# The calls of a six-layer attention and feed-forward kernel in another order on all engines

## The chip, the cores and the metric

The kernel runs on one core of a Trainium2 chip. The metric is the device time of one execution in microseconds (us). The core's engines each work through a queue of their own, in the order in which the program issues: TensorE (PE; matmuls, their weight loads are shown as PEld), VectorE (DVE), ScalarE (ACT), GpSimd (POOL) and SyncE (SP, which here issues most DMAs). Semaphores order work between engines.

## The reference

There are 4 batches of 1024 tokens with 128 features. `xn` is the layer-normalised input.

```
xn = layernorm(x)
s = xn
for i in range(6):
    n1 = layernorm(s, ln1_w[i], ln1_b[i])
    q, k, v = n1 @ wq[i], n1 @ wk[i], n1 @ wv[i]        # 8 heads of 16
    context = einsum('bhnd,bhne->bhde', softmax(k, axis=-2), v)
    s = einsum('bhnd,bhde->bhne', softmax(q, axis=-1), context) @ wo[i] + bo[i] + s
    n2 = layernorm(s, ln2_w[i], ln2_b[i])
    h = n2 @ w1[i]                                       # 512 hidden features
    s = where(h >= 0, h, 0.01 * h) @ w2[i] + s
top1 = argmax(xn @ router_w.T + router_b)                # one of 8 experts
y = (xn @ expert_w[top1].T + expert_b[top1]) * softmax weight of top1
out = x + s * silu(y)
```

## The kernel before, in words

One batch in one layer is an **item**; there are 24, numbered n = 4 * layer + batch. Each item passes through an attention part and a feed-forward part, and the parts of several items run at once. Every engine has one list of calls, written out by hand; nothing else sets the order. A call such as `hidden(n, i)` issues a few instructions, with the waits that they need ahead of them.

The list of an engine has three pieces: the calls up to slot 9, written out one by one; `slot(s)`, repeated for s = 10 to 23; and a written-out end. In slot s the engines work on attention of items s - 2 and s - 1 and on feed-forward of items s - 4 and s - 3.

The chain of an item n, with the engine of each call:

- `statistics1` (DVE), `deviations1` (POOL, with a power that gives 1/deviation; its last result is `shift`), `norm1` (ACT), `blocks_of_norm1` (DVE, a transpose in blocks), `feature_major1` (SP: a store to DRAM and four loads back, which end the transpose), `attention_input` (ACT, writes `xnT`). The first four items go through PE instead (`first_items_by_feature`), and DVE normalises half of them (`first_norm1_half`).
- `keys`, `queries` (PE); `key_maxima`, `query_maxima` (DVE); `exp_keys`, `exp_queries` (ACT); `keys_by_token` (PE, then ACT); `key_sums` (PE), `scale_key_sums` (DVE, writes `gT`), `context` (PE), `mask_context` (DVE), `mixing` (PE), `finish_mix` (DVE); `query_sums`, `sum_reciprocals` (DVE), `scale_queries` (POOL, writes `qsm`), `queries_by_feature` (PE, then ACT, which writes `qsmT`); `attention` (PE), `add_attention` (DVE).
- `statistics2` (DVE), `deviations2` (POOL), `norm2` (ACT), `blocks_of_norm2` (DVE), `feature_major2` (SP), `hidden_input` (ACT), `low_part` (POOL, writes `xn_lo`). The last item goes through PE instead (`norm2_by_feature`), and DVE normalises half of it (`last_norm2_half`).
- Eight chunks i: `hidden(n, i)` (PE, three matmuls of 512 columns: the first product is split in a high and a low part), `slope` (ACT), `leaky` (DVE), `output(n, i)` (PE). After four chunks `add_y` (DVE) adds their sum. `hidden(n, i)` waits until `leaky(n, i - 2)` has freed its half of `psH`:

```
wait(pe, "hid_ready", NF * n + i - 1)
```

`stage_w1` (DVE) and `split_w1` (POOL) prepare the weights of `hidden` for each layer. Item n of batch b starts when `add_y(n - 4, 1)` is done.

The experts run beside this. Tokens are sorted by expert into 40 tiles (`route` to `rows_of_tokens` on DVE, `move_rows` on POOL: an indirect DMA for each 128 tokens; scatters in slots 6 to 9). In slots 11 to 20 one group of four tiles is done: SP loads it with its experts' weights (`load_group`), `rows_by_feature` (DVE) transposes it, `apply_expert` (PE), `expert_bias` (DVE), and SP stores it and loads the next group once `expert_bias` is done. From slot 21 `move_rows` gathers the results back, `weigh` (POOL) scales them by the router's weight, `silu` (ACT) and `gated` (DVE) follow, then `add_input` (POOL) and the stores of the output.

Ahead of all that PE transposes a constant 64 times (`warm_up`), as soon as POOL has made the identity matrix.

## Time and profile before

| what | value |
|---|---|
| runs, median (lowest to highest) | 590.68 us (588.86 to 591.29), 3 runs |
| span of the profiled execution, first to last instruction | 588.1 us |
| instructions in the span | 12233 |
| PE busy | 574.6 us, 98% |
| DVE, ACT, POOL busy | 488.7 us, 434.7 us, 326.8 us |
| granted TensorE clock, mean | 1.000 |

The profile shows the span of the profiled execution; it gives no time beside it, so the span stands for it, and the three runs lie 0.7 to 3.2 us above. A busy PE is not a PE at its peak: the ends of its matmuls are modelled, and a matmul overlaps the next one. A row of the timeline merges equal instructions that follow each other; its count is behind the x.

### The profile page before, as it was taken

Reading aid. Unit: us, or ns where it says so; the run is one execution under the profiler, and the core shown is the slowest. Engines: PE = TensorE matmul, PEld = TensorE weight load, DVE = VectorE, ACT = ScalarE, POOL = GpSimd, SP = SyncE. Lnnn points to the kernel's source line nnn. Section 1 sums busy time; section 2 is a strip of 40 time slices with the busy share of each in tenths; the row PEclk is TensorE's granted clock in tenths of the full one; section 3 lists DMA queues with packets and bytes.
Section 4 is the critical chain, followed back from the end, with each engine's and each line's share of the span. In section 5 each row is a group of like instructions: output and inputs, shape, how many; then the busy total and the mean of one; then the engine's idle time right before and its main releaser. Section 6 shows DMA issues by size and latency. Waiting matters only on the chain.

```text
span 588.1 us, 12233 instructions
## 1 busy us (share of the span) xinstructions
PE 574.6 (98%) x4157; PEld 512.2 (87%) x4157; DVE 488.7 (83%) x831; ACT 434.7 (74%) x764; POOL 326.8 (56%) x396
## 2 busy tenths in 40 slices
PE   7999999999999999999999999999999999999997
PEld 7899888888978989889889898898898898888887
DVE  4887898979878888889889888888898788788675
ACT  2679595875876877868868768768778687687762
POOL 6897145656853863441451542433524767877663
PEclk9999999999999999999999999999999999999999
DMA  8409242323323344445444435445452442432202
GB/s 268 120 12 327 75 161 82 128 91 124 130 86 118 104 130 144 120 132 164 124 136 156 128 127 164 110 154 151 113 164 68 120 148 83 126 130 62 79 37 108
DMA packets 75374, 73.57 MB, mean 125 GB/s; under 512 B 27312, under 2 KB 65584, under 8 KB 75312
## 3 DMA queue, kind: packets, MB, share of 16 engines
q1 hardware_dynamic: 72688, 68.51, 37.1%
q0 software_dynamic: 2048, 4.20, 2.4%
q8 instruction: 33, 0.54, 0.4%
q14 instruction: 29, 0.24, 0.1%
q10 hardware_dynamic: 576, 0.09, 0.1%
HBM read 40.26 MB, written 32.51 MB: 124 GB/s over the span
## 4 chain that ended last, share of the span: by engine, by line
PE 75%; POOL 8%; issue 5%; DVE 4%; DMA 3%; ACT 3%; SPq 1%; another core or an unknown queue 0%; ACTq 0%; DVEq 0%; POOLq 0%
PE psY L538 24%; PE psH L432 6%; PE psT L580 6%; PE psH L433 6%; PE psH L434 6%; PE psS L612 6%; PE psM L592 6%; PE psT L427 5%; PE psT L646 5%; PE psS L481 2%; POOL gate L2130 1%; POOL qsm L2176 1%; DMA turned<-through 1%; POOL gate L2111 1%; POOL rstd L2079 1%
## 5 line engine op out<-in xcount | busy, mean ns | idle before, releaser
L538 PE MATMUL psY<-w_all,hid 128*128 128x128 f32 x1504 | 183.4, 275 | 1.5 <-DVE hid L1599 0.8
L538 PEld LDWEIGHTS psY<-w_all,hid 128*128 128x128 f32 x1504 | 177.0, 192 | 4.9 <-issue 2.3
L1599 DVE TENSOR_TENSOR hid<-psH,hsl 128x512 f32<-128x512 f32 x191 | 126.9, 678 | 17.5 <-ACT hsl L990 16.3
L990 ACT ACTIVATE hsl<-psH 128x512 f32<-128x512 f32 x191 | 108.1, 591 | 36.4 <-PE psH L434 32.7
L2176 POOL TENSOR_TENSOR qsm<-qe,qrec 128x1024 f32<-128x1024 f32 x24 | 46.5, 1938 | 107.9 <-DVE qrec L1675 107.9
L2154 POOL TENSOR_TENSOR xn_lo<-xn,xn_hi 128x512 fp32r<-128x512 f32 x48 | 60.7, 1285 | 66.7 <-ACT xn_hi L1062 65.2
L432 PE MATMUL psH<-xn_hi,w_hi 128*128 128x512 f32 x191 | 85.7, 449 | 1.0 <-DVE hid L1599 1.0
L1028 ACT ACTIVATE xh<-X,shift,rstd 128x128 f32<-128x128 f32 x188 | 77.0, 483 | 7.5 <-POOL shift L2083 7.2
L433 PE MATMUL psH<-xn_hi,w_lo 128*128 128x512 f32 x191 | 75.6, 396 | 0.0
L434 PE MATMUL psH<-xn_lo,w_hi 128*128 128x512 f32 x191 | 75.3, 394 | 0.0
L2079 POOL TENSOR_TENSOR rstd<-veps,minus_half 128x8 f32<-128x8 f32 x44 | 73.3, 1666 | 0.0
L1016 ACT ACTIVATE xh<-X,shift,rstd 128x128 f32<-128x128 f32 x160 | 64.1, 488 | 3.7 <-issue 2.6
L1357 DVE BATCH_NORM_STATS2 st<-X 128x6 f32<-128x256 f32 x176 | 64.2, 419 | 1.1
L1044 ACT ACTIVATE xnT<-turned,lnp 128x1024 f32<-128x1024 f32 x20 | 24.9, 1243 | 45.0 <-DMA turned<-through 45.0
L592 PEld LDWEIGHTS psM<-wq_all,xnT 128*128 128x128 f32 x384 | 46.2, 192 | 7.8 <-issue 7.7
L580 PE MATMUL psT<-xnT,wk_all 128*128 128x512 f32 x96 | 45.9, 601 | 1.5 <-ACT xnT L1044 0.7
L612 PE MATMUL psS<-expkT,xh 128*128 128x128 f32 x384 | 47.2, 276 | 0.0
L592 PE MATMUL psM<-wq_all,xnT 128*128 128x128 f32 x384 | 46.8, 275 | 0.0
L612 PEld LDWEIGHTS psS<-expkT,xh 128*128 128x128 f32 x384 | 44.9, 192 | 1.3 <-ACT expkT L1077 0.9
L1650 DVE TENSOR_REDUCE negkmax<-psT 128x1 f32<-128x1024 f32 x24 | 29.3, 1222 | 19.3 <-PE psT L580 19.3
L646 PEld LDWEIGHTS psT<-mix,qsmT 128*128 128x128 f32 x352 | 41.2, 192 | 4.6 <-issue 3.7
L432 PEld LDWEIGHTS psH<-xn_hi,w_hi 128*128 128x128 f32 x191 | 36.2, 189 | 9.6 <-DVE hid L1599 2.5
(163 smaller groups left out, 997.5 us busy)
## 6 DMA issues: line engine op xcount, KB each, us to landing
through<-turn SPq DMA_DIRECT2D x22, 512.0 KB
turn<-through SPq DMA_DIRECT2D x88, 128.0 KB
through<-blocks SPq DMA_DIRECT2D x20, 512.0 KB
turned<-through SPq DMA_DIRECT2D x80, 128.0 KB
wb<-expert_rows SPq DMA_DIRECT2D x40, 128.0 KB, 2.0
sorted_x<-blocks SPq DMA_DIRECT2D x5, 512.0 KB, 5.5
xs_xsT<-sorted_x SPq DMA_DIRECT2D x40, 64.0 KB, 2.4
sorted_y<-ys SPq DMA_DIRECT2D x10, 256.0 KB, 2.4
```

The source lines that it names most:

```text
L432: nc.tensor.matmul(dst, hi_w, hi_x, start=True, stop=False)
L433: nc.tensor.matmul(dst, lo_w, hi_x, start=False, stop=False)
L434: return nc.tensor.matmul(dst, hi_w, lo_x, start=False, stop=True)
L538: last = nc.tensor.matmul(tile(psY, t), tile(hid[:, c, :], t), w2_all[:, n // NBATCH, c, :], start=(c == 0 and t == 0), stop=(c == NC - 1) ...
L580: last = nc.tensor.matmul(psT[:, h * HALF:(h + 1) * HALF], wk_all[:, n // NBATCH, :], xnT[:, h * HALF:(h + 1) * HALF], start=True, stop=True)
L592: last = nc.tensor.matmul(tile(psM, t), tile(xnT, t), wq_all[:, n // NBATCH, :], start=True, stop=True)
L612: last = nc.tensor.matmul(psS[:, 0:D], tile(xh1[:, n % 2, :], t), tile(expkT, t), start=(t == 0), stop=(t == NT - 1))
L646: last = nc.tensor.matmul(tile(attention_bank(n), t), tile(qsmT, t), mix[:, :], start=True, stop=True)
L990: nc.scalar.activation(hsl[:, i % 2, :], psH[:, i % 2, :], ACT.Copy, scale=SLOPE) \
L1028: last = nc.scalar.activation(tile(xh2, t), xb(X, n % NBATCH, t * P, P), ACT.Identity, bias=shift[:, 1, t:t + 1], scale=rstd[:, 1, t:t + 1])
L1599: nc.vector.tensor_tensor(hid[:, i % NC, :], psH[:, i % 2, :], hsl[:, i % 2, :], ALU.max) \
L2079: nc.gpsimd.tensor_tensor(rstd[:, norm, :], veps[:, norm, :], minus_half[:, :], ALU.pow) \
```

## The change

Every engine's list is written anew. The instructions are the same, but for one wait of PE in `last_hidden_chunk`. In the new `slot(s)` the loop begins at another place of the cycle on each engine, so that the conditions in it (`s > 10` and the like) leave out calls in the first or last pass, and the pieces that were left out stand in the written-out parts. The diff, cut to the places that the text speaks of (the repeated slot of DVE, two pieces of PE's list, the starts of ACT and DVE, POOL's slot and end, and the one new wait):

```diff
@@ SP: three more slots written out; slot(s) works two slots ahead
-                groups(s)
-                feature_major2(s - 2)
-                feature_major1(s)
+                if s < 23 and s + 1 < 23:
+                    groups(s + 2)
+                if s < 23 and s + 1 < 23:
+                    feature_major2(s)
+                if s < 23 and s + 1 < 23:
+                    feature_major1(s + 2)
@@ PE, last_hidden_chunk
                 n = ITEMS - 1
+                pe.wait_ge(sig("xn2_lo_ready"), 2 * ITEMS)
                 pe.wait_ge(sig("attn_done"), ITEMS)
@@ PE, written out
             hidden(3, 2)
-            value_bias(5)
-            attention(4)
+            queries(5)
             hidden(3, 3)
-            output_bias(5)
+            keys_by_token(5)
+            hidden(3, 4)
             output(3, 0)
-            hidden(3, 4)
-            keys(5)
-            queries(5)
+            key_sums(5)
             output(3, 1)
-            keys_by_token(5)
+            hidden(3, 5)
             output(3, 2)
             output(3, 3)
...
             hidden(5, 0)
             hidden(5, 1)
+            keys(7)
+            queries(7)
             hidden(5, 2)
-            keys(7)
             hidden(5, 3)
-            queries(7)
+            keys_by_token(7)
             output(5, 0)
@@ ACT, start
+            act.dma_start(rwT[:, :], router_wT).then_inc(sig("router_loaded"), 16)
             act.dma_start(lnp[:, :, :], ln_params).then_inc(sig("param_loaded"), 16)
-            act.dma_start(bias[:, 0, :], bo[0:1].broadcast_to([P, D])).then_inc(sig("bo_loaded"), 16)
             norm1(0, 0)
...
             feature_major(0, 0)
             act.dma_start(rb_bc[:, :], router_b.rearrange("(a e) -> a e", a=1).broadcast_to([P, E])) \
                 .then_inc(sig("router_loaded"), 16)
-            norm1(1, 1)
+            act.dma_start(bias[:, 0, :], bo[0:1].broadcast_to([P, D])).then_inc(sig("bo_loaded"), 16)
@@ DVE, start
             input_statistics(0)
+            nc.vector.memset(eighths[:, :], 1.0 / H).then_inc(sig("ones_ready"), 1)
             nc.vector.memset(ones256[:, :], 1.0)
+            first_norm1_half(0)
             input_statistics(1)
-            first_norm1_half(0)
-            nc.vector.memset(eighths[:, :], 1.0 / H).then_inc(sig("ones_ready"), 1)
@@ POOL, start
-            earlier_tokens()
+            heads()
             identity()
@@ POOL, slot(s)
-                move_rows(s, 0)
-                move_rows(s, 1)
-                if s % NBATCH == 3 and s < ITEMS:
-                    split_w1(s // NBATCH)
-                low_part(s - 3, 0)
-                low_part(s - 3, 1)
-                deviations2(s - 2)
-                move_rows(s, 2)
-                move_rows(s, 3)
-                deviations1(s)
-                scale_queries(s - 1)
-                if s == ITEMS - 1:
-                    weigh(0)
+                if s < 23:
+                    move_rows(s + 1, 1)
+                if s > 10 and s - 1 < 23:
+                    low_part(s - 3, 1)
+                if s > 10 and s - 1 == ITEMS - 1:
+                    weigh(0)
+                scale_queries(s - 1)
+                if s < 23:
+                    low_part(s - 2, 0)
+                if s < 23 and (s + 1) % NBATCH == 3 and s + 1 < ITEMS:
+                    split_w1((s + 1) // NBATCH)
+                if s < 23:
+                    deviations2(s - 1)
+                if s > 10:
+                    move_rows(s - 1, 3)
+                if s < 23:
+                    deviations1(s + 1)
+                if s < 23 and s + 1 < 23:
+                    move_rows(s + 2, 0)
+                if s < 23:
+                    move_rows(s + 1, 2)
```

PE's slot changes little: `apply_expert` moves ahead of `output(s - 4, 4)` to `(s - 4, 7)`, `output(s - 3, 3)` ahead of `context(s - 1)`, and `queries_by_feature(s - 1)` ahead of `mixing(s - 1)`. Line numbers behind the diff are higher by 9 or 10 on PE, 58 on DVE and 104 on POOL.

Three places in the order of instructions. The first is on PE in the written-out part, from `attention(6)` (the row that writes `psT` from `mix` and `qsmT`) on; three rows that write `psH` are one `hidden` chunk, here chunks 0, 1, ... of item 5. Before:

```order
L646 MATMUL psT<-mix,qsmT 128x128 x8
L432 MATMUL psH<-xn_hi,w_hi 128x512
L433 MATMUL psH<-xn_hi,w_lo 128x512
L434 MATMUL psH<-xn_lo,w_hi 128x512
L432 MATMUL psH<-xn_hi,w_hi 128x512
L433 MATMUL psH<-xn_hi,w_lo 128x512
L434 MATMUL psH<-xn_lo,w_hi 128x512
L432 MATMUL psH<-xn_hi,w_hi 128x512
L433 MATMUL psH<-xn_hi,w_lo 128x512
L434 MATMUL psH<-xn_lo,w_hi 128x512
L580 MATMUL psT<-xnT,wk_all 128x512 x2
```

Now, in the changed kernel:

```order
L656 MATMUL psT<-mix,qsmT 128x128 x8
L441 MATMUL psH<-xn_hi,w_hi 128x512
L442 MATMUL psH<-xn_hi,w_lo 128x512
L443 MATMUL psH<-xn_lo,w_hi 128x512
L441 MATMUL psH<-xn_hi,w_hi 128x512
L442 MATMUL psH<-xn_hi,w_lo 128x512
L443 MATMUL psH<-xn_lo,w_hi 128x512
L590 MATMUL psT<-xnT,wk_all 128x512 x2
L602 MATMUL psM<-wq_all,xnT 128x128 x8
L441 MATMUL psH<-xn_hi,w_hi 128x512
L442 MATMUL psH<-xn_hi,w_lo 128x512
L443 MATMUL psH<-xn_lo,w_hi 128x512
```

`keys(7)` and `queries(7)` have moved between the second and the third chunk, which waits for `leaky` of the first.

The second place is on DVE in a repeated slot with an expert, from `scale_key_sums` (`gT`) to the transposed group of the expert (`xs_xsT`, `rows_by_feature`); `hid` is `leaky`, `ctxT` is `mask_context`, `blocks` is `blocks_of_norm1`, `mix` is `finish_mix`, `X<-X,psY` is `add_y`. Before:

```order
L1683 TENSOR_SCALAR gT<-psS,lnp 128x128
L1675 RECIPROCAL qrec<-qsum 128x64
L1677 RECIPROCAL krec<-ksum 128x1
L1599 TENSOR_TENSOR hid<-psH,hsl 128x512
L1692 TENSOR_TENSOR ctxT<-psS,head_mask 128x128
L1634 STREAM_TRANSPOSE blocks<-xh 128x1024
L1599 TENSOR_TENSOR hid<-psH,hsl 128x512
L1703 SCALAR_TENSOR_TENSOR mix<-psS,krec,bias 128x128
L1599 TENSOR_TENSOR hid<-psH,hsl 128x512
L1544 TENSOR_TENSOR X<-X,psY 128x512
L1520 STREAM_TRANSPOSE xs_xsT<-xs_xsT 128x512
```

Now, in the changed kernel, from the two `leaky` ahead of `query_sums` (`qsum`) on:

```order
L1657 TENSOR_TENSOR hid<-psH,hsl 128x512 x2
L1726 TENSOR_REDUCE qsum<-qe 128x64
L1733 RECIPROCAL qrec<-qsum 128x64
L1735 RECIPROCAL krec<-ksum 128x1
L1741 TENSOR_SCALAR gT<-psS,lnp 128x128
L1578 STREAM_TRANSPOSE xs_xsT<-xs_xsT 128x512
L1750 TENSOR_TENSOR ctxT<-psS,head_mask 128x128
L1692 STREAM_TRANSPOSE blocks<-xh 128x1024
L1657 TENSOR_TENSOR hid<-psH,hsl 128x512 x2
L1602 TENSOR_TENSOR X<-X,psY 128x512
L1761 SCALAR_TENSOR_TENSOR mix<-psS,krec,bias 128x128
```

`rows_by_feature` stands ahead of `mask_context` and `blocks_of_norm1`, and `finish_mix` behind two `leaky` and `add_y`. In the same slot `expert_bias` has moved from ahead of `statistics1(s, 1)` to behind it and `leaky(s - 3, 0)`.

The third place is the end of POOL's list. `gate<-gate,top_weight` is `weigh`, the four rows `veps` to `shift` are `deviations2(23)`, `xn_lo` is `low_part` (of items 22 and 23), `xraw` is `add_input` and `add_last_input`. Before:

```order
L2154 TENSOR_TENSOR xn_lo<-xn,xn_hi 128x512 x2
L2139 TENSOR_TENSOR gate<-gate,top_weight 128x1024
L2074 TENSOR_SCALAR veps<-st 128x8
L2076 TENSOR_SCALAR negmean<-st 128x8
L2079 TENSOR_TENSOR rstd<-veps,minus_half 128x8
L2083 TENSOR_TENSOR shift<-negmean,rstd 128x8
L2196 TENSOR_TENSOR xraw<-xraw,gate 128x1024
L2154 TENSOR_TENSOR xn_lo<-xn,xn_hi 128x512 x2
```

Now, in the changed kernel:

```order
L2258 TENSOR_TENSOR xn_lo<-xn,xn_hi 128x512
L2178 TENSOR_SCALAR veps<-st 128x8
L2180 TENSOR_SCALAR negmean<-st 128x8
L2183 TENSOR_TENSOR rstd<-veps,minus_half 128x8
L2187 TENSOR_TENSOR shift<-negmean,rstd 128x8
L2258 TENSOR_TENSOR xn_lo<-xn,xn_hi 128x512
L2243 TENSOR_TENSOR gate<-gate,top_weight 128x1024
L2234 DMA gate<-sorted_y,row_index 128x128 x2
L2258 TENSOR_TENSOR xn_lo<-xn,xn_hi 128x512
L2300 TENSOR_TENSOR xraw<-xraw,gate 128x1024
L2258 TENSOR_TENSOR xn_lo<-xn,xn_hi 128x512
L2243 TENSOR_TENSOR gate<-gate,top_weight 128x1024
```

`deviations2(23)` stands behind one `low_part` alone, the first `add_input` and the last `weigh` behind `low_part` of item 23.

## Rows read from the trace of the kernel before

**Rows 1.** Stages: from:to, length, busy us of PE, PEld, DVE, ACT, POOL (instructions).

```profile
0.00:12.23 12.23, 9.08 (x66) 9.03 (x67) 5.04 (x20) 2.93 (x5) 6.58 (x17) 1.00 0.78 264
...
51.00:226.00 175.00, 170.98 (x1208) 149.64 (x1207) 147.47 (x258) 131.78 (x241) 102.41 (x117) 1.00 0.36 120
226.00:443.90 217.90, 217.90 (x1601) 196.82 (x1600) 190.42 (x310) 168.40 (x297) 89.32 (x108) 1.00 0.47 138
443.90:536.90 93.00, 92.02 (x657) 80.89 (x657) 75.57 (x120) 72.61 (x131) 65.26 (x74) 1.00 0.36 113
536.90:584.70 47.80, 46.48 (x327) 41.20 (x325) 36.00 (x55) 30.62 (x49) 30.33 (x22) 1.00 0.19 70
```

**Rows 2.** Timeline of PE: start, length, what, [idle before <- releaser].

```profile
52.18 0.49 PE L620 MATMUL psS<-gT,wv_all 128*128 128x128 f32 x2
...
129.55 1.06 PE L538 MATMUL psY<-w_all,hid 128*128 128x128 f32 x8
131.39 1.16 PE L538 MATMUL psY<-w_all,hid 128*128 128x128 f32 x8 [0.79 <-DVE hid L1599]
...
168.32 0.50 PE L432 MATMUL psH<-xn_hi,w_hi 128*128 128x512 f32 x1 [0.79 <-DVE hid L1599]
...
219.26 1.09 PE L427 MATMUL psT<-ident,expk 128*128 128x128 f32 x8 [0.38 <-ACT expk L1069]
...
559.75 0.28 PE L538 MATMUL psY<-w_all,hid 128*128 128x128 f32 x1
```

**Rows 3.** Timeline of PE, `keys` in slots 14 and 15, and 22 and 23.

```profile
306.24 1.88 PE L580 MATMUL psT<-xnT,wk_all 128*128 128x512 f32 x4
...
329.20 1.88 PE L580 MATMUL psT<-xnT,wk_all 128*128 128x512 f32 x4
...
489.50 1.98 PE L580 MATMUL psT<-xnT,wk_all 128*128 128x512 f32 x4 [0.23 <-ACT xnT L1044]
...
512.42 1.98 PE L580 MATMUL psT<-xnT,wk_all 128*128 128x512 f32 x4 [0.16 <-ACT xnT L1044]
```

**Rows 4.** Timelines of POOL and DVE at the start.

```profile
8.31 0.20 POOL L2094 TENSOR_TENSOR both_shift<-negmean,both_rstd 128x8 f32<-128x8 f32 x1
...
10.98 1.10 DVE L1380 TENSOR_SCALAR xh<-xraw,both_rstd,both_shift 128x128 f32<-128x128 f32 x4
```

**Rows 5.** DMA issues: what, queue, count, KB each, median us to landing.

```profile
wb<-expert_rows SPq DMA_DIRECT2D x40, 128.0 KB, 2.0
...
bias<-in_bo_dram ACTq DMA_DIRECT2D x1, 64.0 KB, 5.9
```

**Rows 6.** Timelines of DVE, SP and ACT in a repeated slot with an expert.

```profile
305.04 0.69 DVE L1526 TENSOR_TENSOR ys<-psS,wb 128x512 f32<-128x512 f32 x1 [0.21 <-PE psS L481]
...
309.08 3.69 SPq L312 DMA_DIRECT2D wb<-expert_rows  x4
...
315.79 0.35 DVE L1683 TENSOR_SCALAR gT<-psS,lnp 128x128 f32<-128x128 f32 x1 [0.32 <-PE psS L612]
...
317.33 1.24 DVE L1634 STREAM_TRANSPOSE blocks<-xh 128x1024 f32<-128x1024 f32 x1
...
320.51 0.70 DVE L1520 STREAM_TRANSPOSE xs_xsT<-xs_xsT 128x512 f32<-128x512 f32 x1
...
326.61 1.24 ACT L1044 ACTIVATE xnT<-turned,lnp 128x1024 f32<-128x1024 f32 x1 [2.10 <-DMA turned<-through]
```

**Rows 7.** Timelines of POOL and DVE in a late slot.

```profile
498.29 0.20 POOL L2083 TENSOR_TENSOR shift<-negmean,rstd 128x8 f32<-128x8 f32 x1
...
501.80 1.25 DVE L1634 STREAM_TRANSPOSE blocks<-xh 128x1024 f32<-128x1024 f32 x1 [1.01 <-ACT xh L1016]
```

**Rows 8.** Timelines of POOL, DVE and PE at the end.

```profile
556.93 1.90 POOL L2139 TENSOR_TENSOR gate<-gate,top_weight 128x1024 f32<-128x1024 f32 x1
...
562.00 2.57 DVE L1391 TENSOR_SCALAR xh<-X,rstd,shift 128x128 f32<-128x128 f32 x4
...
564.67 1.07 PE L427 MATMUL psM<-ident,xh 128*128 128x128 f32 x8 [0.76 <-issue]
```

More of the change, by code:

```diff
@@ L817, in _ @@
+            output(4, 4)
             mixing(6)
[L818 to L823 removed]
             output(4, 5)
@@ new lines, in slot @@
+                if s > 10:
+                    statistics2(s - 3)
+                if s > 10:
+                    add_y(s - 5, 1)
+                if s > 10:
+                    statistics1(s - 1, 1)
+                if s > 10:
+                    leaky(s - 4, 0)
+                if s > 10 and group_of(s - 1) is not None:
+                    expert_bias(group_of(s - 1))
+                if s > 10:
+                    key_maxima(s - 2)
+                if s > 10:
+                    leaky(s - 4, 1)
@@ L1951, in slot @@
[L1951 to L1964 removed]
+                if s > 10:
+                    mask_context(s - 2)
@@ L1966, in _ @@
+                if s > 10:
+                    blocks_of_norm1(s - 1)
+                if s > 10:
+                    leaky(s - 4, 4)
+                if s > 10:
+                    leaky(s - 4, 5)
+                add_y(s - 4, 0)
             for s in range(10, 24):
                 slot(s)
+            finish_mix(21)
+            leaky(19, 6)
+            stage_w1(23 // NBATCH)
+            statistics1(23, 0)
+            add_attention(21)
+            leaky(19, 7)
+            statistics2(21)
@@ new lines, in _ @@
+            add_y(19, 1)
+            statistics1(23, 1)
+            leaky(20, 0)
+            key_maxima(22)
+            leaky(20, 1)
+            query_maxima(22)
+            leaky(20, 2)
+            blocks_of_norm2(21)
+            leaky(20, 3)
+            query_sums(22)
+            scale_key_sums(22)
+            sum_reciprocals(22)
+            blocks_of_norm1(23)
+            mask_context(22)
+            leaky(20, 4)
+            leaky(20, 5)
+            finish_mix(22)
+            leaky(20, 6)
```

832 lines of the change are left out of this document (445 added, 387 removed).

## Prediction

> **What bounds the kernel now.** I read the sums of stages first. TensorE (PE) has work in 217.9 of the 217.9 us between 226 and 443.9 us [rows 1]: there the engine's own queue sets the time, and an order that keeps its instructions the same can take nothing out. What can be saved lies in the other stages: by idle time 4.0 us between 51 and 226, 1.0 between 443.9 and 536.9, 1.3 between 536.9 and 584.7, and the 12.2 us before the first useful matmul, in which PE is busy 9.1 us, nearly all of it warm-up [rows 1].
>
> Then I read PE's timeline, because idle time tells too little. The trace shows each f32 matmul as two pieces and draws a piece of 128 columns 0.28 us long, yet eight pieces (one `output` chunk) take 1.06 us: a next one starts (1.06 - 0.28) / 7 = 0.111 us after the one before. At 131.39 the view shows 0.79 us idle; eight pieces that need 0.89 held the place for 131.39 - 129.55 = 1.84, so 0.95 were lost [rows 2]. Up to 0.28 - 0.11 = 0.17 us of each wait hide in the drawn ends, and short waits hide altogether. Read from start to start, the stretch 51 to 226 loses about 10 us in some forty places, the first at 52.18 and the last of size at 219.26 (0.38 shown, 0.54 lost) [rows 2].
>
> The starts of `keys` give the length of a slot. With an expert group it is 329.20 - 306.24 = 22.96; late, without one, 512.42 - 489.50 = 22.92 [rows 3], though the expert's eight pieces of 0.111, 0.89 us, are gone. So each late slot hides about 0.9 us of waits, of which the idle column tells a quarter.
>
> **The change part by part.** No instruction is added or taken away but for one wait of PE, in `last_hidden_chunk`; it asks for what `hidden(23, 4)` ahead of it has already waited for, and costs nothing. The pieces keep their 0.111 steps, so PE's work is fixed, and the sum is one of waits.
>
> *Start.* In the profile of before VectorE (DVE) begins its half of the first normalised item at 10.98, behind the statistics of item 1 [rows 4]; its input, `both_shift`, was there at 8.51 [rows 4]. Now it stands in front of them. At best PE's first useful matmul moves from 12.23 to the end of the warm-up, which starts later by the three head-mask instructions on POOL now ahead of the identity; I put the best at 0.7. Against it, the load of `bias` on ACT's queue is issued behind `feature_major(0, 0)`; it takes 5.9 us to land [rows 5], and DVE's `output_bias(0)` waits for it with `query_maxima(0)` queued behind, and PE's `key_sums(0)` behind that. Bounds: 0.7 won, 3 lost. Since PE has other transposes and logits queued there, I take 0.2 won.
>
> *Written-out slots.* The clearest of the forty places are of one kind. At 168.32 `hidden(5, 2)` waits 0.79 for DVE's `leaky(5, 0)` [rows 2]: PE has only `hidden(5, 1)` between. Now `keys(7)`, 1.88 us as such calls are drawn [rows 3], and the sixteen pieces of `queries(7)` stand between. At 131.39 `output(3, 3)` waits for a `leaky` that DVE runs behind its passes over item 5's queries and behind `blocks_of_norm1(6)`; now `queries(5)` comes ahead of `hidden(3, 3)`, no longer behind `hidden(3, 4)`, and `blocks_of_norm1(6)` behind that `leaky`. `attention(5)` gets `output(3, 4)` ahead of it; `attention(7)` gets nothing. Read in the same way over the whole stretch, more chunks have something of another item between them and their consumer. But DVE is busy 147.5 of 175 us there [rows 1], and what an order takes out here it can put in there. Bounds: 8 won (all but the small ones) and 1.5 lost. The two places named give 1.9 alone; I take 4.5 won, a little under the middle of 1.9 and 8, for DVE's load.
>
> *Repeated slots with an expert (ten).* Nothing can be won; the question is what is lost. Times here are after `keys(n)` = 306.24. DVE's `expert_bias` ended at 305.73, 0.5 before [rows 6]; it now stands behind one more `leaky`, about 1.5 after. The group's loads follow it: their issues ended at 312.77 and the last needs 2.0 to land [rows 5], some 8.7 after `expert_bias`; now about 10.2. `rows_by_feature`, 0.70 long [rows 6], which needs them, has moved up from behind `add_y` to a place ahead of `mask_context`, which DVE reaches at about 10.6 (`gT` ended at 316.14, 9.9, and one `leaky` more now precedes it [rows 6]). So there are 0.4 us of slack. Behind it `mask_context` waits for `context`, which PE now runs one `output` chunk, 0.9 us, later, so that `blocks_of_norm1` starts at 11.8 instead of 11.1 [rows 6]; its store queues on SP behind one that the later group loads have held up, by my estimate 0.4 more. In before `attention_input` ended at 327.85, 1.35 before the `keys` that wait for it [rows 3, 6]. About 1.1 of these are now spent. `finish_mix` too comes later, behind two `leaky` and an `add_y`, close to when `attention` needs it. What is late next is `keys`, and with it all of PE. Bounds: 0 and 13 (worked out under the rivals); I take 0.1 per slot, 1.0 lost.
>
> *Late slots.* With gathers on POOL, `shift` of the next item came at 498.49, 9.0 after `keys`, because four gathers stand ahead of `deviations1`, and `blocks_of_norm1` waited 1.0 for ACT [rows 3, 7]. Now two gathers or none stand there. But up to six then stand ahead of `low_part(n, 1)` and `scale_queries`, which can become the new wait. The most that can be won is 0.9 in each of three slots; bounds 2.5 won, 1 lost; I take 0.8 won.
>
> *End.* At 564.67 `norm2_by_feature(23)` waited 0.76, and up to 0.17 more in the drawn ends [rows 8]. Its input is late: `weigh(3)`, 1.90 us, stood ahead of `deviations2(23)`, and DVE's half took 2.57 for four operations that took 1.10 at the start [rows 4, 8]. Now `weigh(3)` comes behind the last `low_part`, and the `add_input` that ran beside DVE's half comes later too. So this wait goes. The chain of item 23's attention may keep the rest of the stage's 1.3 us of idle time: six gathers now stand ahead of its `scale_queries`. Bounds 2.3 won and 0; I take 1.3 won. The last 3.4 us behind PE's end stay.
>
> **The sum:** -0.2 - 4.5 + 1.0 - 0.8 - 1.3 = -5.8 on the span of 588.1, so 582.3. The runs shown have a median of 590.68, 2.6 above that span; the same difference gives 584.9.
>
> **Rivals.** (1) *More is won:* almost every written-out wait goes, the repeated slots lose nothing, and start, late slots and end win 0.5, 2 and 2: -12.5, 578.2. For it speaks that PE has work queued at each place. Against it stands DVE, at 84% in the stretch. (2) *The waits only move:* the written-out stretch wins nothing, since DVE's queue sets it: -1.3, 589.4, no change. For it speaks DVE's load. Against it stand places such as 168.32, where PE had ready work behind the waiting instruction [rows 2]. (3) *Slower:* `rows_by_feature` makes DVE's queue wait for the group's loads. If the whole 2.0 us by which `expert_bias` is later, and the 0.70 of `rows_by_feature` itself, reach `blocks_of_norm1`, `keys` comes 2.0 + 0.7 - 1.35 = 1.3 us late in each of ten slots: +13 in place of +1, so +6.2 and 596.9. It decides from 1.0 us per slot on. Against it speaks the slack of 0.4 us and that only 1.1 of the 1.35 is spent by my count. (4) *PE has room in its steps:* in the repeated slots weight loads are busy 196.8 of 217.9 us [rows 1]. If the order let matmuls follow by that measure, 21.1 us would go there alone, 569.6. Against it, the steps are the same 0.111 us in all parts of the trace, and the order changes none. Of this the Trainium skill (Perfetto Trace Analysis, Identifying the Most-Contended Engine) says that matmul busy time is a poor measure of the distance to the limit, and that weight-load busy time is a better one; by it PE would not be the limit in these slots, and by the rows it is.
>
> **How the numbers follow.** My forecast has a chance of 0.53, rival 1 has 0.10, rival 2 has 0.20, rival 3 has 0.15 and rival 4 has 0.02. About 0.5%, 3 us, is what a measurement of this kernel tells from no change: the three runs shown differ by 2.4. The forecast and rivals 1 and 4 are faster, 0.65; rival 2 is the same, 0.20; rival 3 is slower, 0.15. The forecast alone spans 581 to 588 by the bounds of its two largest terms. The range for 8 in 10 takes in rival 2 and half of rival 1: 579.5 to 590.5.
>
> **What would show it.** The start: PE's first transposes of `xh` before 12. The written-out slots: `hidden(5, 2)` without a wait on `leaky`, and idle time between 51 and 226 about half of 4.0 us. The repeated slots: starts of `keys` 22.95 to 23.1 apart, and DVE with little idle time ahead of `rows_by_feature`; 23.9 or more apart means rival 3. The late slots: a distance under 22.9, and if not, a wait on `qsm` or `xn_lo`. The end: no wait at `norm2_by_feature(23)`, and DVE's half near 1.1 us. My prediction is wrong if the slots with an expert stretch by 0.5 us or more, or if PE's waits between 51 and 226 keep their sum at other places.

## The result, and the profile after

The changed kernel takes 601.96 us (median of 5 runs, 600.73 to 602.52) against 591.29 for the kernel before on the same chip (5 runs): ratio 1.0181, 95% interval 1.016 to 1.0202. It is slower by 10.7 us, where 5.8 fewer were forecast. The profiled execution has a span of 600.2, 12.1 more than before.

First the stages again, cut where PE passes the same places of the program as in [rows 1]. The columns are those of [rows 1]; the last three are the granted clock, the DMA share and GB/s.

```profile
0.00:12.10 12.10, 9.63 (x69) 9.64 (x70) 5.19 (x21) 2.94 (x5) 6.96 (x18) 1.00 0.84 277
51.00:222.40 171.40, 168.78 (x1213) 150.36 (x1213) 147.65 (x260) 130.52 (x238) 100.14 (x114) 1.00 0.32 102
222.40:449.10 226.70, 221.11 (x1594) 196.02 (x1592) 190.70 (x308) 169.49 (x297) 87.50 (x107) 1.00 0.45 132
449.10:543.40 94.30, 91.17 (x646) 80.58 (x647) 75.51 (x119) 75.89 (x133) 64.39 (x73) 1.00 0.36 110
543.40:597.30 53.90, 49.29 (x336) 43.31 (x335) 41.38 (x56) 30.57 (x49) 33.06 (x24) 0.97 0.19 64
```

The second row is 3.6 us shorter than its row of before, the third 8.8 longer, the fourth 1.3 longer, the fifth 6.1 longer. The repeated slots, in which PE had no idle time, now have 5.6 us of it. For comparing kernels I cut at the starts of `keys(9)`, `keys(19)` and `keys(23)`:

| | to `keys(9)` | 9 to 19 | 19 to 23 | to the end of the span |
|---|---|---|---|---|
| before | 213.7 | 230.3 | 92.9 | 51.2 |
| after | 210.1 | 239.0 | 94.3 | 56.8 |
| difference | -3.6 | +8.7 | +1.4 | +5.5 |

So the written-out part won, and each later part lost. PE's `keys` in the changed kernel, to be held against [rows 3]:

```profile
352.29 0.70 PE L590 MATMUL psT<-xnT,wk_all 128*128 128x512 f32 x1 [0.28 <-ACT xnT L1076]
...
375.97 0.70 PE L590 MATMUL psT<-xnT,wk_all 128*128 128x512 f32 x1 [0.31 <-ACT xnT L1076]
...
401.52 0.70 PE L590 MATMUL psT<-xnT,wk_all 128*128 128x512 f32 x1 [0.98 <-ACT xnT L1076]
```

The slots with an expert are 23.68 and 25.55 long here in place of 22.96, and `keys` waits for `xnT`, which it never did there before. Why `xnT` is late is read on SP. First before, in the slot of `keys` at 306.24 [rows 3] (an SP row is the issue of the transfers, not their flight):

```profile
305.76 0.38 SPq L320 DMA_DIRECT2D sorted_y<-ys  x1
306.18 2.15 SPq L308 DMA_DIRECT2D xs_xsT<-sorted_x  x4
...
313.61 0.73 SPq L352 DMA_DIRECT2D through<-turn  x1
316.67 1.75 SPq L332 DMA_DIRECT2D turn<-through  x4
318.59 0.34 SPq L341 DMA_DIRECT2D through<-blocks  x1
322.08 1.92 SPq L332 DMA_DIRECT2D turned<-through  x4
```

And after, in the slot of `keys` at 352.29:

```profile
354.06 0.38 SPq L320 DMA_DIRECT2D sorted_y<-ys  x1
354.49 2.17 SPq L308 DMA_DIRECT2D xs_xsT<-sorted_x  x4
357.41 3.69 SPq L312 DMA_DIRECT2D wb<-expert_rows  x4
361.20 0.97 SPq L352 DMA_DIRECT2D through<-turn  x1
364.80 1.75 SPq L332 DMA_DIRECT2D turn<-through  x4
366.65 0.38 SPq L341 DMA_DIRECT2D through<-blocks  x1
370.22 1.73 SPq L332 DMA_DIRECT2D turned<-through  x4
```

DVE in the same slot, `rows_by_feature` and `blocks_of_norm1`:

```profile
363.61 0.71 DVE L1578 STREAM_TRANSPOSE xs_xsT<-xs_xsT 128x512 f32<-128x512 f32 x1 [0.68 <-DMA wb<-expert_rows]
...
364.42 1.23 DVE L1692 STREAM_TRANSPOSE blocks<-xh 128x1024 f32<-128x1024 f32 x1
```

Counted from `keys`: the store `sorted_y` that waits for `expert_bias` went from -0.5 to +1.8. The loads of `wb` went from 2.8 to 5.1 and now end at 8.8; `through<-turn`, which was issued at 7.4 when its data was there, stands behind them at 8.9. Its loads wait for it to land (10.4, now 12.5), `through<-blocks` stands behind those loads (12.35, now 14.36, though its data was there at 13.36), and the loads of `turned`, the input of `xnT`, went from 15.84 to 17.93. That is 2.09 later. The prediction had 1.35 of slack for it; 0.74 is left over, and the slot is 23.68 - 22.95 = 0.73 longer.

`xnT` is not all. Read from start to start, PE loses 4.8 us at `keys` in these ten slots; the rest of the 8.7 is 1.8 at two `hidden` that wait for `split_w1`, 1.3 at two that wait for `leaky`, and 0.8 at `output`.

### The profile page after: what moved, and what is told of

It reads as the page before. It is cut to its first block, busy times and chain, and to the rows that moved or that the text cites. A ratio compares the mean times of both kernels' runs of the same rounds, so it can differ in the third digit from the quotient of the medians.

```text
span 600.2 us, 12235 instructions
## 1 busy us (share of the span) xinstructions
PE 578.2 (96%) x4157; PEld 514.6 (86%) x4157; DVE 491.4 (82%) x831; ACT 438.1 (73%) x766; POOL 327.4 (55%) x396
## 4 chain that ended last, share of the span: by engine, by line
PE 36%; DMA 18%; SPq 14%; issue 11%; POOL 10%; DVE 6%; ACT 3%; ACTq 0%; POOLq 0%; DVEq 0%
PE psY L547 8%; DMA through<-turn 7%; DMA through<-blocks 6%; SPq L332 5%; DMA turned<-through 5%; SPq L308 3%; PE psT L590 3%; PE psT L436 3%; POOL gate L2234 3%; PE psT L656 3%; PE psH L441 3%; PE psM L602 3%; SPq L311 3%; SPq L312 3%; PE psH L442 2%
## 5 line engine op out<-in xcount | busy, mean ns | idle before, releaser
L1022 ACT ACTIVATE hsl<-psH 128x512 f32<-128x512 f32 x191 | 110.8, 590 | 46.7 <-PE psH L443 44.1
L656 PE MATMUL psT<-mix,qsmT 128*128 128x128 f32 x352 | 43.5, 277 | 0.3 <-ACT qsmT L1122 0.3
```

Source lines behind the costliest of these rows:

```text
L656: last = nc.tensor.matmul(tile(attention_bank(n), t), tile(qsmT, t), mix[:, :], start=True, stop=True)
L1022: nc.scalar.activation(hsl[:, i % 2, :], psH[:, i % 2, :], ACT.Copy, scale=SLOPE) \
```

## The experiments

Each run is compared with the kernel before on its own chip. The time at which the first part ends differs by 2.0 to 2.5 us between executions of one order (one reason stands in the last section), so places are compared by the length of stages.

**Which part costs what.** Three kernels take the new order for one part alone, on all engines.

> The order of the changed kernel for the calls of the written-out first nine slots alone, on every engine; the repeated slots and the end keep the order of before. In the trace of the changed kernel the 9th `keys` starts 3.6 us earlier than in that of before (210.13 against 213.72). If the three pieces act apart from each other, this kernel is about 3.6 us faster than before (about 587.5, ratio 0.994). Rival: what the first part wins is given back in the slots behind it, because an earlier start there meets the same loads and the same DVE queue; then it is within 1 us of before (ratio 1.000).

> The order of the changed kernel for the calls of the repeated slots (10 to 23) alone, on every engine. Between the 9th and the 23rd `keys` the changed kernel is 10.1 us longer than before (8.7 up to the 19th, 1.4 behind it). If the new order of the slot itself is the cause, this kernel is 9 to 11 us slower than before (about 601, ratio 1.017). Rival: the slots are only slow because the written-out part hands them another state of the queues; then under 4 us slower (under 595).

> The order of the changed kernel for the calls of the written-out end alone. From the 23rd `keys` on the changed kernel takes 5.5 us more than before. If the end's order is the cause, this kernel is about 5.5 us slower than before (about 596.5, ratio 1.009). Rival: the end is only long because the slots ahead leave DVE and POOL behind; then within 1.5 us of before (under 592.5).

Measured: 587.68 (ratio 0.9942, 0.9926 to 0.9958), 602.95 (1.021, 1.0171 to 1.0249) and 595.94 (1.0076, 1.0049 to 1.0104). Each part acts without the others, and the rivals of all three fall. They do not add up to the microsecond: by these medians -3.4, +11.8 and +4.8 make 13.2, where the whole change cost 10.7. Nine to nineteen takes 237.3 in the second kernel, 230.4 in the first and third.

**The slots: which call.** The diff of the first run moves one call of DVE, the second the other:

```diff
 scale_key_sums(s - 2)
-rows_by_feature(g)
 mask_context(s - 2)
 blocks_of_norm1(s - 1)
 leaky(s - 4, 4); leaky(s - 4, 5); add_y(s - 4, 0); finish_mix(s - 2)
+rows_by_feature(g)
```

> The changed kernel with one call of DVE put back in each of the ten slots with an expert: `rows_by_feature` stands behind `add_y(s-4, 0)` and `finish_mix` again, no longer ahead of `mask_context` and `blocks_of_norm1`. Theory 1 (DVE's queue waits for the expert's loads there, and `blocks_of_norm1`, the stores, `attention_input` and `keys` come late by it): most of the 8.7 us between the 9th and the 19th `keys` goes, so 6 to 9 us faster than the changed kernel, 593 to 596. Rival theory (the slot is longer because of the order on the other engines: `slope` and `hidden_input` on ACT, `split_w1` and `low_part` on POOL, the expert's place on PE): at most 2 us faster than the changed kernel, 600 or more, and `keys` stay 23.6 or more apart.

Measured: 601.84, ratio 1.0191 (1.0162 to 1.022); nine to nineteen 238.5. Nothing came back. DVE no longer waits at `rows_by_feature` in that kernel (it starts at 367.45 right behind `finish_mix`), and `keys` still waits for `xnT`. Theory 1, and with it the mechanism of the prediction's rival 3, falls.

```diff
 add_y(s - 4, 1)
+expert_bias(g)
 statistics1(s, 1)
 leaky(s - 3, 0)
-expert_bias(g)
```

> The changed kernel with the other DVE call put back in the ten slots with an expert: `expert_bias` stands ahead of `statistics1(s, 1)` again, no longer behind `leaky(s-3, 0)`; `rows_by_feature` stays where the change put it. Theory 2, formed from the run before (put back, `rows_by_feature` won nothing): SP's queue carries the delay. `expert_bias` ends 2.2 us later after `keys`; so do the loads of the next group on SP; the store `through<-turn` of the feed-forward part, 8.9 us after `keys` where it was 7.4, stands behind them, its loads behind its landing (12.6 where they were 10.0), the store `through<-blocks` behind those (14.4 where it was 12.4), and `xnT` is 2 us later after `keys`. Then this kernel has `through<-turn` at 7.4 again, the slots are 23.0 to 23.3 apart but for the two with `split_w1`, and it is 5 to 8 us faster than the changed kernel: 594 to 597. Rival (ACT's and POOL's order makes `xnT` late): at most 2 us faster, 600 or more.

Measured: 593.75, ratio 1.0057 (1.0035 to 1.0079); nine to nineteen 230.8, so 8.2 of the 8.7 us are back, with `rows_by_feature` still early. `through<-turn` is at 333.52, 7.4 behind `keys` at 326.16.

> The kernel before with that one call of DVE moved as the change moves it: `expert_bias` behind `statistics1(s, 1)` and `leaky(s-3, 0)` in the ten slots, all else as before. Theory 2: the loads on SP come about 2 us later and the stores behind them; the slots lose once the 1.35 us of slack are used, some 0.5 to 0.8 us each, so 4 to 8 us slower than before (595 to 599). Rival: within 1.5 us of before, under 592.6.

Measured: 594.85, ratio 1.0066 (1.0044 to 1.0088); nine to nineteen 234.4, 4.1 more than before. The one call costs this much in the old order too, nearly all of it at `keys`. The other half of the 8.7 appears only together with the rest of the change: the waits for `split_w1` and `leaky` named above are not in this run, and they go when `expert_bias` goes back.

**The slots: by which queue.** Moving `expert_bias` also moves other work on DVE, so SP was edited alone.

```diff
 sp.dma_start(through2, blocks2)          # through<-turn
+load_weights(g)                          # four loads of wb, taken from load_group
 sp.wait_ge(sig("through2_ready"), 16 * (k + 1))
```

> The changed kernel with SP's order alone mended; DVE's order stays as the change made it, `expert_bias` late and `rows_by_feature` early. The four loads of the experts' weights (`wb`, 3.7 us of SP's queue) stand behind the store `through<-turn` of `feature_major2` and ahead of its loads, where SP waits for that store to land anyway; `rows_by_feature` waits for the loads of the tokens alone. Theory 2 (SP's queue carries the delay): `through<-turn` is issued 7.4 us after `keys` again instead of 8.9, `through<-blocks` at 13 to 13.6 instead of 14.4, `keys` stand 23.0 to 23.5 apart and 5 to 8 us come back: 594 to 597. Rival (the late `expert_bias` costs by what it displaces in DVE's queue): at most 2 us come back, 600 or more.

Measured: 607.01, ratio 1.0286 (1.0253 to 1.032): a miss. My sum for it was wrong. The store was back at 7.5, but the four loads ended at 12.5, so the loads of `turn` began at 12.6, `through<-blocks` came at 14.5, as in the changed kernel, and the loads of `turned` at 18.7, 0.8 later than there. It told only that SP's order moves the time. The next two kernels put two loads of `wb` behind each store, the first in the changed kernel, the second in the kernel before with `expert_bias` late:

```diff
 sp.dma_start(through2, blocks2)          # through<-turn
+load_weights(g, (0, 1))
...
 sp.dma_start(through1, blocks1[:, :])    # through<-blocks
+load_weights(g, (2, 3))
```

> The changed kernel with SP's order alone mended, and this time with the stores in their old places. In the run before (all four `wb` loads between `through<-turn` and its loads) the store `through<-turn` came back to 7.5 us after `keys`, but the four loads ended only at 12.5, the loads of `turn` began at 12.6 and `through<-blocks` at 14.5, as late as in the changed kernel; the slots were 24 to 25 us and it was 5 us slower than the changed kernel, not faster. Now two `wb` loads stand behind `through<-turn` and two behind `through<-blocks`, so the loads of `turn` can start at 10.5 and `through<-blocks` at 13 to 13.3 after `keys`, with the loads of `turned` at 15.8 to 16.5. DVE's order is that of the change. Theory 2 (SP's queue carries the delay): `keys` stand 23.0 to 23.4 apart, 5 to 8 us come back, 594 to 597. Rival (the late `expert_bias` costs by what it displaces in DVE's queue, or the late weights hold the expert on PE): at most 2 us come back, 600 or more.

> The kernel before with `expert_bias` late on DVE, as in the run that lost 4 to 5 us by that alone (ratio 1.0066), and with the same edit of SP: two `wb` loads behind `through<-turn` and two behind `through<-blocks`. Theory 2: `through<-blocks` is issued 12.4 to 12.8 us after `keys` again, in place of 13.7 to 14.5, the loads of `turned` at 15.5 to 16, and the loss goes: within 1.5 us of before, ratio 0.998 to 1.0025. Rival: the loss stays, ratio 1.005 or more.

Measured: the first 603.89, ratio 1.0215 (1.0175 to 1.0255), a miss again; the second 590.99, ratio 1.0007 (0.999 to 1.0025), the loss gone with `expert_bias` still late. In the first the wait of `keys` was gone, but the change has also moved `apply_expert` on PE ahead of four `output` chunks, and there it now waited for the weights loaded last, which landed at 348.00:

```profile
348.09 1.13 PE L509 MATMUL psS<-wb,xs_xsT 128*128 128x128 f32 x8 [0.43 <-issue]
```

The row shows 0.43; from start to start it lost 0.60, and 1.85 in the worst slot. So `apply_expert` went back:

```diff
 attention(s - 2)
-apply_expert(g)
 output(s - 4, 4); output(s - 4, 5); output(s - 4, 6); output(s - 4, 7)
+apply_expert(g)
```

> The changed kernel with SP's loads of the weights two and two, as before, and on PE `apply_expert` back behind `output(s-4, 7)`, where it stood before the change; DVE's order is that of the change, `expert_bias` late. In the run with SP's order alone `keys` waited for `xnT` once, not in every slot, but `apply_expert`, which the change moved ahead of `output(s-4, 4)`, now waited 0.6 to 1.9 us from start to start in each slot, for the two weights that SP loads last; the time was 603.9. With the four `output` chunks (3.5 us) ahead of it again that wait goes. Theory 2: `keys` stand 23.0 to 23.4 apart, 594 to 597. Rival (`expert_bias` late costs by itself, on DVE or PE): 600 or more.

Measured: 592.63, ratio 1.0029 (1.0016 to 1.0042); nine to nineteen 230.35, against 230.26 before. SP in the slot of `keys` at 347.32:

```profile
354.69 0.34 SPq L354 DMA_DIRECT2D through<-turn  x1
355.79 1.76 SPq L312 DMA_DIRECT2D wb<-expert_rows  x2
359.11 1.75 SPq L332 DMA_DIRECT2D turn<-through  x4
360.96 0.38 SPq L341 DMA_DIRECT2D through<-blocks  x1
362.09 1.73 SPq L312 DMA_DIRECT2D wb<-expert_rows  x2
364.59 1.76 SPq L332 DMA_DIRECT2D turned<-through  x4
```

`through<-blocks` is at 13.6 and `turned` at 17.3, and the slot is 23.16, with `expert_bias` still late on DVE. This kernel differs from the changed one on SP and on PE; the place of `apply_expert` is not the cause by itself, since it stands early in the run in which 8.2 us came back. In the old order the two kernels with the late `expert_bias` differ on SP alone, and nine to nineteen goes from 234.4 to 231.0. So the late `expert_bias` cost through SP's queue and not by its place on DVE.

**The late slots.** In the changed kernel PE waits there for POOL, behind six gathers. POOL, then PE:

```profile
481.68 0.94 POOL L2234 DMA_INDIRECT gate<-sorted_y,row_index  x1 [0.30 <-issue]
482.64 1.29 POOL L2258 TENSOR_TENSOR xn_lo<-xn,xn_hi 128x512 fp32r<-128x512 f32 x1
483.86 1.95 POOL L2280 TENSOR_TENSOR qsm<-qe,qrec 128x1024 f32<-128x1024 f32 x1
490.82 1.27 POOL L2258 TENSOR_TENSOR xn_lo<-xn,xn_hi 128x512 fp32r<-128x512 f32 x1 [5.01 <-ACT xn_hi L1094]
```

```profile
483.98 0.50 PE L441 MATMUL psH<-xn_hi,w_hi 128*128 128x512 f32 x1 [0.83 <-POOL xn_lo L2258]
...
485.87 0.88 PE L436 MATMUL psT<-ident,qsm 128*128 128x128 f32 x6 [0.22 <-POOL qsm L2280]
```

POOL then idles 5.0 us. This run puts POOL's list of the change into the kernel before, for slots 10 to 23 (the diff leaves out `split_w1` and `weigh`):

```diff
-move_rows(s, 0); move_rows(s, 1)
-low_part(s - 3, 0); low_part(s - 3, 1); deviations2(s - 2)
-move_rows(s, 2); move_rows(s, 3); deviations1(s); scale_queries(s - 1)
+move_rows(s + 1, 1); low_part(s - 3, 1); scale_queries(s - 1); low_part(s - 2, 0)
+deviations2(s - 1); move_rows(s - 1, 3); deviations1(s + 1)
+move_rows(s + 2, 0); move_rows(s + 1, 2)
```

> The kernel before with POOL's order of the changed kernel in slots 10 to 23 and nothing else. In the changed kernel PE waits 1.2 and 0.75 us for POOL's `split_w1` in two slots, and from slot 20 on `xn_lo` and `qsm` come late behind the gathers. If POOL's order is a second cause by itself, 2 to 4 us slower than before (593 to 595); rival: the waits on POOL come from what the other engines hand it late, and this is within 1 us of before.

Measured: 595.51, ratio 1.0071 (1.0051 to 1.009), a little above the range. All of it is in the late slots: nine to nineteen is 230.2, nineteen to twenty-three 98.3, and there PE waits 4.6 us for `xn_lo` in three places. So `split_w1` behind `low_part` costs nothing by itself; with `expert_bias` put back its waits in the changed kernel were gone too.

**The end.** Rows of DVE near the end of the changed kernel, and then of PE:

```profile
580.43 2.38 DVE L1610 TENSOR_TENSOR gate<-gate,X 128x1024 f32<-128x1024 f32 x1
...
583.93 2.41 DVE L1619 TENSOR_TENSOR X<-gate,X 128x1024 f32<-128x1024 f32 x1
...
589.82 2.75 DVE L1631 TENSOR_TENSOR xraw<-xraw,gate 128x512 f32<-128x512 f32 x1 [0.55 <-POOL xraw L2294]
592.49 0.41 DVE L1648 TENSOR_TENSOR hid<-psT,hsl 128x256 f32<-128x256 f32 x1
592.82 0.68 DVE L1657 TENSOR_TENSOR hid<-psH,hsl 128x512 f32<-128x512 f32 x1
```

```profile
590.76 0.61 PE L574 MATMUL psS<-w_all,hid 128*128 128x128 f32 x4
593.55 0.91 PE L574 MATMUL psY<-w_all,hid 128*128 128x128 f32 x4 [2.18 <-DVE hid L1657]
594.26 1.06 PE L574 MATMUL psS<-w_all,hid 128*128 128x128 f32 x4
595.12 1.06 PE L574 MATMUL psY<-w_all,hid 128*128 128x128 f32 x4
```

`leaky(23, 6)`, the last DVE row shown, had its input from ACT at 589.85 but stands behind the add of `last_output(0)`; it starts at 592.82, and PE waits 2.18 for it. Four pieces then take 0.86 from start to start, about 0.21 each, where they took 0.111.

```diff
 last_output(0)                # only its first operation, the product with psY
 last_leaky(0); leaky(23, 6); last_leaky(1)
+add_last_output(0)            # its second, the add into xraw
```

> The kernel of the run with the end's order alone (595.9), and the second operation of `last_output(0)` on DVE, the add into `xraw`, stands behind `leaky(23, 6)` and both `last_leaky`. In that run this add waited 0.54 for POOL's `add_last_input` and took 2.75, and `leaky(23, 6)` behind it let PE wait 2.2 us, after which PE's last 16 pieces were 0.213 us apart in place of 0.111. Theory: this queue is what the end loses; PE's wait goes, its last pieces keep 0.111, and the kernel is 2.5 to 4.5 us faster than the run with the end's order alone: 591.5 to 593.5. Rival: the add only moves to the last place of the chain and its 3.3 us come back there, behind PE; then at most 1 us is won, 595 or more.

Measured: 592.23, ratio 1.0029 (1.0012 to 1.0047), against 1.0076 with the add in its place: about 2.8 us won. PE's last wait is gone and its pieces step by 0.111:

```profile
583.52 0.61 PE L586 MATMUL psS<-w_all,hid 128*128 128x128 f32 x4
583.97 0.61 PE L586 MATMUL psY<-w_all,hid 128*128 128x128 f32 x4
584.41 0.61 PE L586 MATMUL psS<-w_all,hid 128*128 128x128 f32 x4
```

Not all of the 2.8 is the wait: in two kernels that had it the clock of TensorE stayed up to the end (last section), and they take 55.6 from `keys(23)` on. From there on this one takes 54.1 us, still 2.9 more than before. Of these, 0.9 lies behind PE's last matmul, where the add now stands, and some 0.3 is work that the new end has moved behind `keys(23)` (`queries(23)`, against two `hidden` chunks); the rest, waits of PE for DVE of 0.3 to 1.1 us, no run takes apart.

**All together, and a better version.** The first kernel joins the edits of `expert_bias` and of the last add to one on POOL, here for slot 21:

```diff
-move_rows(22, 0); move_rows(21, 2); move_rows(22, 1); low_part(18, 1); scale_queries(20)
+low_part(18, 1); move_rows(21, 3); scale_queries(20); move_rows(22, 0); move_rows(22, 1)
 low_part(19, 0); deviations2(20); deviations1(22)
```

> The changed kernel with three places mended: `expert_bias` ahead of `statistics1(s, 1)` again; POOL's gathers of slots 21 to 23 spread (two ahead of each `scale_queries` and four behind it, behind `low_part(s-3, 1)` and `deviations1`, instead of six ahead of `low_part(s-3, 1)` and `scale_queries`); the second add of `last_output(0)` behind `leaky(23, 6)` and both `last_leaky`. If these three are the causes of what the change lost, the stages go as follows: 9th to 19th `keys` 230.5 to 231 (as with `expert_bias` alone put back), 19th to 23rd 91.5 to 93 in place of 94.3, from the 23rd on 52.5 to 54.5 in place of 56.8; in all some 13 to 15 us under the changed kernel, 587 to 589, a little under before. Rival: the late slots and the end are bound by the order on the other engines, and only `expert_bias` counts: 593 to 594, as in that run.

Measured: 591.82, ratio 1.0019 (1.0005 to 1.0033); stages 232.4, 93.2 and 54.1. The total missed its range by 3 us. The first stage is 1.6 over that of the run with `expert_bias` alone put back, nearly all of it in one slot of 24.62, where SP's loads of the group were issued in 3.50 and those of `turned` in 3.02 us, against 2.18 and 1.90 there; why, no run shows. The waits on `xn_lo` in the late slots fell from three to one, but `keys` now waited for `xnT` in their place (four times from `keys(19)` on, 2.3 us). The rest of the late slots' loss is thus not in POOL's gathers alone; it stays open. The next kernel starts from the first part alone:

```diff
 move_rows(s, 0); move_rows(s, 1); low_part(s - 3, 0); low_part(s - 3, 1); deviations2(s - 2)
+deviations1(s)
 move_rows(s, 2); move_rows(s, 3)
-deviations1(s)
...
-weigh(3)
 deviations2(23)
+weigh(3)
 add_input(0, 1)
```

> The changed kernel's order for the written-out first nine slots, the order of before behind it, and two edits on POOL there: in slots 21 to 23 `deviations1(s)` stands ahead of the gathers `move_rows(s, 2)` and `(s, 3)` and no longer behind them, and `deviations2(23)` ahead of `weigh(3)`. With the first part alone the time was 587.7 (ratio 0.9942). If `shift` behind four gathers is what makes `keys` late in the late slots, the three slots win 0.3 to 0.9 us each and the end the 0.9 of `norm2_by_feature(23)`: 584.5 to 586.5, ratio under 0.992. Rival: `low_part` and `scale_queries` behind the same gathers wait as long as before, so nothing is won: 587.7.

Measured: 587.96, ratio 0.9953 (0.9936 to 0.997), a miss: nineteen to twenty-three is 91.8 against 92.7 in the first run, but the end is 51.2 as before, and the total cannot be told from the first part alone. Counted from `keys(23)`, `shift` of item 23 came 1.85 us earlier. DVE, and then PE, of that kernel:

```profile
557.94 0.69 DVE L2211 TENSOR_TENSOR hid<-psH,hsl 128x512 f32<-128x512 f32 x1 [0.91 <-ACT hsl L1326]
558.54 2.58 DVE L2004 TENSOR_SCALAR xh<-X,rstd,shift 128x128 f32<-128x128 f32 x4
```

```profile
561.23 0.95 PE L448 MATMUL psM<-ident,xh 128*128 128x128 f32 x7 [0.77 <-issue]
```

DVE's half (the second row) stood behind a `leaky`, not behind `weigh`, and was slow.

```diff
 weigh(3)
-add_input(0, 1)
 low_part(23, 0); low_part(23, 1); add_last_input()
+add_input(0, 1)
```

> The kernel of the run before this one that had the first part and late POOL's order (588.0), with one more edit on POOL: `add_input(0, 1)` stands behind `add_last_input`, no longer ahead of `low_part(23, 0)`. In that run `shift` of item 23 came 2.8 us earlier (555.86 in place of 558.64) and `norm2_by_feature(23)` still waited 0.93 from start to start, since DVE's half stood behind `leaky(22, 3)` and took 2.58 us beside POOL's `weigh` and `add_input`, where four such operations took 1.10 at the start. Theory: DVE is slow while POOL runs two-input operations of 1024 columns; `add_input` ran 557.9 to 560.3, over most of the half. With POOL idle there the half takes 1.1 to 1.5 and the wait is under 0.2 from start to start; 0.5 to 1.0 us won. Rival: the half is slow by its own operands (its input `X` and two columns), and takes 2.5 again; nothing won.

Measured: 587.6, ratio 0.9946 (0.9924 to 0.9967). The theory holds at the place, as DVE shows:

```profile
558.92 1.11 DVE L2004 TENSOR_SCALAR xh<-X,rstd,shift 128x128 f32<-128x128 f32 x4
...
571.77 3.15 DVE L2165 TENSOR_TENSOR gate<-gate,X 128x1024 f32<-128x1024 f32 x1
```

The half takes 1.11 and `norm2_by_feature(23)` no longer waits, but POOL's two adds now follow one another and `gated(2)` takes 3.15 beside them; the gain is given back. So the best versions are the first run and these two: 0.5 to 0.6% faster than before, all alike, and 2.3% faster than the changed kernel.

## Why the prediction was wrong, point by point

**The start (-0.2).** `keys(0)` starts at 13.95, 0.65 earlier, near the best bound of 0.7; the ten executions with the new start have it between 13.50 and 14.60, the seven with the old at 14.52 to 14.69. DVE's half starts 2.55 earlier than in [rows 4], and PE's first transposes of `xh` come before 12, as said:

```profile
11.62 1.04 PE L436 MATMUL psH<-ident,xh 128*128 128x128 f32 x8
```

**The written-out slots (-4.5).** Right in sign, too large: up to `keys(9)` 3.6 were won, 0.65 of them at the start. Read from start to start, against the median step of each kind of matmul, the waits of over 0.04 us in this stretch fell from 9.1 us in 46 places to 5.5 in 24; the idle time fell from 4.0 to 2.6, less than by the half that was expected. The first part alone, start included, is 3.4 us faster. Of the two places that I argued from, one went as I said: no `output` waits any more where `output(3, 3)` lost 0.95 [rows 2]. The other did not:

```profile
164.83 1.98 PE L590 MATMUL psT<-xnT,wk_all 128*128 128x512 f32 x4 [0.71 <-ACT xnT L1076]
166.65 1.95 PE L602 MATMUL psM<-wq_all,xnT 128*128 128x128 f32 x16
168.35 0.48 PE L441 MATMUL psH<-xn_hi,w_hi 128*128 128x512 f32 x1
```

`hidden(5, 2)` no longer waits, but `keys(7)`, moved ahead of it, waits 0.71 for its own input: of the 0.79 in [rows 2] little was won there. Elsewhere an `output` at 91.83 no longer loses its 0.91, and new waits for POOL's `qsm` and `xn_lo` (0.65, 0.58 and 0.53) take part of the gain back.

**The repeated slots (+1.0).** This term failed: 8.7, not 1.0. The failing step is "its store queues on SP behind one that the later group loads have held up, by my estimate 0.4 more". The sum had 1.1 for that store, 0.7 on DVE and 0.4 on SP; it came 2.0 late, 1.0 on DVE and 1.0 on SP, and the loads behind it 2.1, more than the slack of 1.35. I saw the queue, but guessed the number instead of following SP's calls through the slot, though all durations lay in the trace: the loads of `wb` end at 6.5 before [rows 6], `through<-turn` was issued at 7.4, so `expert_bias` had 0.84 us to be late before a store would be held up, and it was 2.3 late. The loads of `turn`, the next store and the loads of `turned` then come late by as much and more (the store 1.5, then 2.1, 2.0, 2.1). The 0.4 us of slack at `rows_by_feature` was misread too: by the sum's own rows the last load lands 314.77 - 305.73 = 9.0 behind `expert_bias`, not 8.7, which leaves 0.1, and DVE waited 0.68 there. Rival 3 named the right slots, but as its mechanism that wait on DVE, and nothing was won when it was taken away; the condition of 1.0 us per slot was nearly met (0.87) by another queue, so its nearness to the result is luck.

**The late slots (-0.8).** They lost 1.4. The text named the new wait, `low_part` and `scale_queries` behind up to six gathers, as a bound of 1; it should have been the value: the six gathers keep POOL for 7.4 us (475.27 to 482.62). With half of the move alone, `deviations1` ahead of the gathers in the order of before, the late slots took 91.8 in one kernel and 92.5 in the next, which has the same late slots, against 92.7 without it: a gain is not shown.

**The end (-1.3).** It lost 5.5. The step named was met in its sign alone: `norm2_by_feature(23)` no longer waits, but the `hidden` ahead of it waits 0.67 instead, and DVE's half took 2.84, not 1.1, with `weigh(2)` now beside it (POOL, 567.54 to 569.43). DVE, then PE:

```profile
567.19 2.84 DVE L1449 TENSOR_SCALAR xh<-X,rstd,shift 128x128 f32<-128x128 f32 x4
```

```profile
570.69 0.50 PE L441 MATMUL psH<-xn_hi,w_hi 128*128 128x512 f32 x1 [0.67 <-DVE hid L1657]
```

That the half was late because of `weigh(3)` is refuted by the run in which `shift` came 1.85 us earlier and the wait stayed. The loss itself lies where the prediction did not look: that "the last 3.4 us behind PE's end stay" took for granted that nothing ahead of PE's last chunks had moved, and of DVE's calls behind its half none was costed.

**The other rivals.** Rival 4, room in PE's steps, falls: weight loads are busy 196.0 of 226.7 us in the changed kernel's stretch, and no slot with an expert in any of these kernels came under 22.9. The Trainium skill (Perfetto Trace Analysis, Identifying the Most-Contended Engine) takes that busy time for a better measure of the distance to the limit than matmul busy time. An estimate by it makes 14% of that stretch room; no order here reached any of it in these slots.

## What to carry to other kernels

When a call moves, follow every queue that waits for its result, one issue after the other, before a slack is named: count each gap on that way and what grows between the gaps. Here the loads' issues ended 2.3 us late, a gap of 0.84 on SP left 1.5, the store's longer way to its loads made that 2.1 again, and PE's 1.35 left 0.74. A written list that wins in one part can lose in another, so try the parts apart; here the part worth keeping was one of three. Ahead of an engine's last work nothing may stand that is not needed for it, as `leaky(23, 6)` shows.

## What the runs showed of the hardware

Some of DVE's operations wait for POOL, others do not. `X<-gate,X` started at 583.93 and took 2.41, where it takes 1.22 in the kernel before; POOL's add ran to 585.26, and DVE ended 1.08 behind it, so it took the time that POOL still needed and then its own. `gate<-gate,X` (2.38 beside `weigh`, 1.22 with POOL idle), the add into `xraw` (2.75 and 0.69) and the half with `shift` (2.58 and 1.11) went the same way. `leaky`, which reads a matmul result in `psH`, took 0.69 beside POOL's adds and 0.68 without. The Trainium skill (SBUF — State Buffer, SBUF: two separate sides) says that the pair of ports that the two engines share goes for a whole instruction to the one that starts first, and that DVE needs it, among others, for an instruction with two inputs in SBUF while POOL's reads SBUF too. The rows agree: `gate`, `X` and `xraw` lie in SBUF, `psH` does not.

After PE's wait of 2.2 us at the end the granted clock fell from 1.00 (589.7 to 591.4) to 0.80 (593.5 to 594.2) and 0.50, the lower of the two levels, to PE's end. The wait does not always bring this: it stands in seven of the profiled executions, and in two of them (the run with `expert_bias` put back and the last of those on SP's order) the clock stayed at 1.00 to PE's end. Those two took 55.6 us from `keys(23)` on, the other five 56.2 to 56.9, so about 1 us of the 5.5 is the clock. Without the wait, with the add behind `leaky(23, 6)`, it stayed at 1.00 to PE's end.

The clock bears on the first part too. In four of the seven profiled executions with the old first part it was 0.50 from about 57 to 61 us, and `keys(9)` began at 215.2 to 215.8; in the other three, that of the kernel before among them, it stayed at 1.00, and `keys(9)` began at 213.3 to 213.7. Ahead of it PE did the same in all seven, with one wait of about 0.26 at 56.9. In none of the ten with the new first part did it fall there. Of 97 timed executions of the kernel before, 40 had a mean clock of 0.998 or less and took 1.8 us more in the median than the others; of 21 with only the first part new, or that and POOL's late edits, none had. So part of what the new first part wins in the medians can be the clock; how much, no run separates.
